# GELU in two instructions with the first output tile behind the first of them, and the general path as a loop over head groups

**Profiler page.** The page is one execution under the profiler, slowest core; times in us unless marked ns, Lnnn a source line. Parts: engine busy times, 40 slices in busy tenths (PEclk is TensorE's granted clock), DMA queues, the critical chain, the costliest instruction groups (busy, mean ns, idle before and its releaser), DMA issues.

```text
span 1487.1 us, 20712 instructions
## 1 busy us (share of the span) xinstructions
PE 1387.4 (93%) x8014; PEld 630.7 (42%) x8014; DVE 591.0 (40%) x1377; ACT 1096.3 (74%) x1354; POOL 47.4 (3%) x70
## 2 busy tenths in 40 slices
PE   7989989998679999999999998999999999999987
PEld 5668776786322223223223322322333333433347
DVE  5556675676730223313323231441441243144133
ACT  3544334445469999999999988889887798788843
POOL 2000000000110000000000000000000000000000
PEclk9999999999889999999999999999998999999999
DMA  9410001001385000000000353601000000000000
GB/s 302 158 46 1 1 0 57 1 12 41 117 160 90 23 12 12 26 28 23 26 26 14 45 118 48 155 29 46 14 12 15 22 12 12 22 15 1 5 11 15
DMA packets 35047, 66.05 MB, mean 44 GB/s; under 512 B 6202, under 2 KB 20092, under 8 KB 34204
## 3 DMA queue, kind: packets, MB, share of 16 engines
q1 hardware_dynamic: 29580, 43.24, 13.0%
q0 software_dynamic: 5360, 21.37, 3.9%
HBM read 42.70 MB, written 22.02 MB: 44 GB/s over the span
## 4 chain that ended last, share of the span: by engine, by line
PE 76%; ACT 13%; DVE 7%; issue 4%; DMA 1%; DVEq 0%; SPq 0%; ACTq 0%
PE PS L1461 25%; PE PS L1444 18%; ACT PX L992 10%; PE PS L1543 3%; PE PS L1511 2%; PE PS L1228 2%; PE PS L1231 2%; PE PS L1492 2%; PE PS L1241 2%; PE PS L1190 1%; PE PS L1191 1%; PE PS L1192 1%; PE PS L1526 1%; PE PS L1494 1%; PE PS L1493 1%
## 5 line engine op out<-in xcount | busy, mean ns | idle before, releaser
L992 ACT ACTIVATE PX<-PS 128x1024 f32<-128x1024 f32 (+1 forms) x928 | 880.0, 1101 | 123.7 <-PE PS L1444 84.5
L1461 PE MATMUL PS<-PX,V 128*32 128x512 f32 (+1 forms) x3712 | 501.8, 613 | 11.9 <-DVE OT L2126 8.0
L1444 PE MATMUL PS<-QST,stack 50*128 50x512 f32 (+1 forms) x1856 | 382.9, 472 | 18.8 <-issue 13.8
L1444 PEld LDWEIGHTS PS<-QST,stack 50*128 50x128 f32 (+1 forms) x1856 | 155.9, 186 | 410.8 <-ACT PX L992 332.5
L1461 PEld LDWEIGHTS PS<-PX,V 128*32 128x32 f32 (+1 forms) x3712 | 74.0, 108 | 161.7 <-issue 113.6
L2126 DVE COPY OT<-PS 128x512 f32<-128x512 f32 x32 | 22.1, 692 | 217.5 <-PE PS L1461 216.1
L823 ACT ACTIVATE PH<-PS 128x512 fp32r<-128x512 f32 (+1 forms) x52 | 31.2, 600 | 80.0 <-PE PS L1171 69.2
L1543 PE MATMUL PS<-W,HIDT 128*128 128x256 f32 x192 | 51.7, 415 | 9.7 <-ACT HIDT L976 9.7
L2161 DVE RECIPROCAL REC<-REC 128x256 f32<-128x256 f32 x30 | 52.6, 1753 | 1.0
L1543 PEld LDWEIGHTS PS<-W,HIDT 128*128 128x128 f32 x192 | 36.7, 201 | 35.3 <-issue 30.8
L841 ACT ACTIVATE TR<-PS,small 128x128 f32<-128x128 f32 x32 | 10.0, 364 | 51.1 <-PE PS L1231 51.1
(11 more groups left out here) (220 smaller groups left out, 1577.4 us busy)
## 6 DMA issues: line engine op xcount, KB each, us to landing
QST<-q_parts SPq DMA_DIRECT2D x192, 64.0 KB
q_parts<-PARTS POOLq DMA_DIRECT2D x16, 512.0 KB, 3.3
stack<-k_parts SPq DMA_DIRECT2D x24, 200.1 KB, 6.5
stack<-k_parts SPq DMA_DIRECT2D x18, 256.0 KB
k_parts<-KPARTS POOLq DMA_DIRECT2D x8, 512.0 KB, 3.2
v_cross<-V POOLq DMA_DIRECT2D x1, 3328.0 KB, 13.1
V<-v_cross SPq DMA_DIRECT2D x2, 1664.0 KB, 12.9
k_parts<-PARTS POOLq DMA_DIRECT2D x6, 512.0 KB, 3.4
```

The source lines that it names most:

```text
L992: act.activation(exp_place(a, h)[0:kr, :, :], PS[0:kr, slot:slot + 2, :], ACT.Exp, scale=SCALE).then_inc(at["exp"], 1)
L1444: ins = pe.matmul(PS[0:kr, score_slot(a, h) + jj, :], KST[a][lo:lo + NROW, pair, kt * P:kt * P + kr].bitcast(F32R), QST[lo:lo + NROW, pair ...
L1461: ins = pe.matmul(PS[32 * j:32 * j + 32, 6, :], V[0:kr, kt, 2 * (g // 2 * GH + j) + g % 2, :], exp_place(a, 2 * (c * steps + t) + j // 2)[ ...
```

**Old kernel.**

- median of 3 runs: 1489.96 us (1488.52 to 1492.16)
- profiled execution: 1488.8 us, span 1487.1 us
- mean granted TensorE clock: 0.969
- TensorE matmuls busy: 1387.4 us (93%)
- ScalarE busy: 1096.3 us (74%)
- VectorE busy: 591.0 us (40%)
- chain that ended last: TensorE 76%, ScalarE 13%, VectorE 7%, issue 4%
- instruction queues (q8, q14): 69 packets, 1.13 MB; 38 packets, 0.31 MB

**Reference program.**

```python
def _mha(q_in, kv_in, wq, bq, wk, bk, wv, bv, wo, bo):
    ...
    scores = jnp.einsum('bhqd,bhkd->bhqk', q, k) * HD ** (-0.5)
    p = jax.nn.softmax(scores, axis=-1)
    o = jnp.einsum('bhqk,bhkd->bhqd', p, v)
...
x = x + _mha(h, context, ca_wq, ...)
h = _layernorm(x, ln3_g, ln3_b)
h = jax.nn.gelu(h @ mlp_w1.T + mlp_b1, approximate=False) @ mlp_w2.T + mlp_b2
return x + h
```

**Patch.** The GELU over 128 x 4096 becomes two instructions over 128 x 2048; each waits for its own half of the hidden blocks, and each raises the semaphore. The "o" quarters 0 and 1 of a tile wait for the first, 2 and 3 for the second. All four quarters of the first output tile stand in step 37; the other three tiles have two quarters in every second step from 39 to 49. In the general path the loop over the four head groups becomes a loop of the program in place of unrolled code, for TensorE and VectorE; the keys of one group at a time are loaded to the first place of the stack, and loaded back at the end.

```diff
--- before.py
+++ after.py
@@ -67,7 +67,7 @@
 REST = [
     {"y": [6, 9, 12, 15], "h": [21, 24], "u": [27, 31, 38, 42], "n": [52, 56]},
     {"y": [5, 7, 9, 11], "h": [17, 18], "m": list(range(20, 28)) + list(range(29, 36)) + [35],
-     "o": [37, 37, 39, 39, 42, 42, 43, 43, 45, 45, 46, 46, 48, 48, 49, 49]},
+     "o": [37, 37, 37, 37, 39, 39, 41, 41, 43, 43, 45, 45, 47, 47, 49, 49]},
 ]
 
 LAST_REST = {"y": [5, 7, 9, 11], "h": [18, 19], "u": [22, 23, 24, 25], "n": [30, 31], "flag": [36], "w1": [42, 45]}
@@ -545,13 +545,14 @@
 
         for a in range(2):
             steps = GROUPS * NKS[a]
-            def load_q(c, g, s_to):
+            def load_q(c, g, s_to, place=None):
+                pair = 2 * (g if place is None else place)
                 for b, part in enumerate(QBLOCK):
                     rows = qd[a][part, g * GH * HD:(g + 1) * GH * HD, bass.ds(c * CHUNK, CHUNK)] \
                         .rearrange("(j two d) n -> two d j n", two=2, d=HD)
                     for odd in range(2):
                         at_ = odd * HALF + b * HD
-                        sp.dma_start(QST[at_:at_ + HD, 2 * g:2 * g + 2, :], rows[odd]).then_inc(s_to, 16)
+                        sp.dma_start(QST[at_:at_ + HD, pair:pair + 2, :], rows[odd]).then_inc(s_to, 16)
 
             def load_shift(c, g, s_to):
                 rows = sd[a][:, g * GH:(g + 1) * GH, bass.ds(c * CHUNK, CHUNK)] \
@@ -611,18 +612,29 @@
                 sp.wait_ge(A[a]["flag"], decision(f)[2])
                 bounded = sp.value_load(flag[0:1, f:f + 1], min_val=0, max_val=1)
 
+                def load_staged_keys(g):
+
+                    for b, part in enumerate(KBLOCK):
+                        rows = kd[a][part, g * GH * HD:(g + 1) * GH * HD, :] \
+                            .rearrange("(j two d) n -> two d j n", two=2, d=HD)
+                        for odd in range(2):
+                            at_ = odd * HALF + b * HD
+                            sp.dma_start(KST[a][at_:at_ + HD, 0:2, 0:KEYS[a]], rows[odd]).then_inc(G[f]["q"], 16)
+
                 def one(c):
                     for g in range(GROUPS):
-                        if g:
-
-                            sp.wait_ge(G[f]["max"], (c * GROUPS + g) * GH * TPC)
-                        load_q(c0 + c, g, G[f]["q"])
+                        sp.wait_ge(G[f]["max"], (c * GROUPS + g) * GH * TPC + 1)
+                        load_q(c0 + c, g, G[f]["q"], 0)
+                        load_staged_keys(g)
                     sp.wait_ge(G[f]["split"], c + 1)
                     sp.dma_start(sd[a][:, :, bass.ds((c0 + c) * CHUNK, CHUNK)].rearrange("r h n -> h r n"), Rp[:]) \
                         .then_inc(G[f]["stored"], 16)
 
                 with sp.If(bounded < 1):
 
+                    for i in range(len(s_kst[a])):
+                        ones = 2 if a == 0 and i in (0, CHUNKS, CHUNKS + 1, CHUNKS + 2) else 0
+                        sp.wait_ge(s_kst[a][i], 16 * (KLOADS + ones))
                     wait_parts_stored(sp, (1 + a) * CHUNKS + c0 + n)
                     sp.wait_ge(S["shift_stored"], 16 * (a * CHUNKS + c0 + n))
                     if f == 2:
@@ -636,6 +648,7 @@
                         with sp.Fori(0, n) as c:
                             one(c)
                     sp.wait_ge(G[f]["stored"], 16 * n)
+                    load_staged_keys(0)
                     if f < 2:
                         for g in range(GROUPS):
                             load_q(0, g, G[f]["q"])
@@ -972,8 +985,11 @@
 
             def gelu(q):
 
-                act.wait_ge(at["unit_taken"], HID // P * (q + 1))
-                act.activation(HIDT[:], HIDT[:], ACT.Gelu).then_inc(at["gelu"], 1)
+                w = HID // P // 2
+                for half in range(2):
+                    act.wait_ge(at["unit_taken"], HID // P * q + w * (half + 1))
+                    act.activation(HIDT[:, half * w:(half + 1) * w], HIDT[:, half * w:(half + 1) * w], ACT.Gelu) \
+                        .then_inc(at["gelu"], 1)
 
             def chunk(c, first):
                 for t in range(steps):
@@ -1375,22 +1391,20 @@
                 bounded = pe.value_load(flag[0:1, f:f + 1], min_val=0, max_val=1)
 
                 def one(c):
-                    for g in range(GROUPS):
-                        pe.wait_ge(G[f]["q"], 16 * QLOADS * (c * GROUPS + g + 1))
+                    with pe.Fori(0, GROUPS) as g:
+                        pe.wait_ge(G[f]["q"], (c * GROUPS + g) * (16 * (QLOADS + KLOADS)) + 16 * (QLOADS + KLOADS))
                         for j in range(GH):
+                            lo = (j % 2) * HALF
                             for tt in range(TPC):
-                                if g or j or tt:
-
-                                    pe.wait_ge(G[f]["max"], (c * GROUPS + g) * GH * TPC + j * TPC + tt)
-                                lo, pair = (j % 2) * HALF, 2 * g + j // 2
+                                pe.wait_ge(G[f]["max"], (c * GROUPS + g) * (GH * TPC) + (j * TPC + tt + 1))
                                 for b, (n, w) in enumerate(pieces(KEYS[a])):
                                     w += w % 2
                                     ins = pe.matmul(PS[:, b, 0:w],
-                                                    QST[lo:lo + ROWS, pair, tt * P:(tt + 1) * P].bitcast(F32R),
-                                                    KST[a][lo:lo + ROWS, pair, n:n + w].bitcast(F32R),
+                                                    QST[lo:lo + ROWS, j // 2, tt * P:(tt + 1) * P].bitcast(F32R),
+                                                    KST[a][lo:lo + ROWS, j // 2, n:n + w].bitcast(F32R),
                                                     start=True, stop=True)
                                 ins.then_inc(G[f]["scores"], 1)
-                    pe.wait_ge(G[f]["max"], (c + 1) * GROUPS * GH * TPC)
+                    pe.wait_ge(G[f]["max"], (c + 1) * (GROUPS * GH * TPC) + 1)
                     for tt in range(TPC):
                         ins = pe.matmul(PS[0:HEADS, 4, tt * P:(tt + 1) * P], sm(MX + tt * HEADS, HEADS),
                                         ident[:], start=True, stop=True)
@@ -1410,9 +1424,8 @@
                         with pe.Fori(0, n_chunks) as c:
                             one(c)
                     pe.wait_ge(G[f]["split"], n_chunks)
-                    if f < 2:
-
-                        pe.wait_ge(G[f]["q"], 16 * GROUPS * (QLOADS * n_chunks + QSLOADS))
+                    pe.wait_ge(G[f]["q"], 16 * (GROUPS * (QLOADS + KLOADS) * n_chunks + KLOADS
+                                                + (GROUPS * QSLOADS if f < 2 else 0)))
                 if f == 1:
                     pe.sem_inc(at["decided"], 1)
 
@@ -1537,8 +1550,8 @@
                 if kind == "n":
                     norm(3 * CHUNKS + q, CHUNK, 7, share(2))
                 if kind == "o":
-                    if first:
-                        pe.wait_ge(at["gelu"], q + 1)
+                    if part % 2 == 0:
+                        pe.wait_ge(at["gelu"], 2 * q + 1 + part // 2)
                     for k in share(HID // P):
                         ins = pe.matmul(PS[:, 7, 0:D], HIDT[:, k, i * P:(i + 1) * P], W2[:, k, :],
                                         start=(k == 0), stop=(k == HID // P - 1))
@@ -2091,13 +2104,14 @@
 
                 def one(c):
                     gch.base, gch.n = c, 0
-                    for g in range(GROUPS):
+                    with ve.Fori(0, GROUPS) as g:
                         for j in range(GH):
                             for tt in range(TPC):
-                                n = (c * GROUPS + g) * GH * TPC + j * TPC + tt
-                                ve.wait_ge(G[f]["scores"], n + 1)
-                                ve.tensor_reduce(sm(MX + tt * HEADS + g * GH + j), flat[:, 0:KEYS[a]], AX,
-                                                 ALU.max, negate=True).then_inc(G[f]["max"], 1)
+                                n = (c * GROUPS + g) * (GH * TPC) + (j * TPC + tt + 1)
+                                ve.wait_ge(G[f]["scores"], n)
+                                ve.tensor_reduce(small[:, bass.ds(g * GH + (MX + tt * HEADS + j), 1)],
+                                                 flat[:, 0:KEYS[a]], AX, ALU.max, negate=True) \
+                                    .then_inc(G[f]["max"], 1)
                                 ve.wait_ge(G[f]["max"], n + 1)
                     ve.wait_ge(G[f]["rows"], c + 1)
                     two([Rp[:, r, :] for r in range(NPART)], PS[0:HEADS, 4, :], gch).then_inc(G[f]["split"], 1)
@@ -2106,6 +2120,7 @@
                     ve.wait_ge(G[f]["stored"], 16 * (c + 1))
 
                 with ve.If(bounded < 1):
+                    ve.sem_inc(G[f]["max"], 1)
                     if f == 2:
                         one(0)
                     else:
```

**Effect.** The kernel now needs 1.5% less time.

The changed kernel takes 1467.16 us (median of 4 runs, 1464.29 to 1473.21), the kernel before 1491.06 us in the runs beside it. The ratio is 0.9846, interval 0.981 to 0.9882. Measured again with other kernels it takes 1472.79 us against 1489.63 us, ratio 0.9879, interval 0.9858 to 0.9899. So it is 17 to 24 us faster; the forecast was 7 us, a time of 1482.9 us.

A forecast was written before the change was run, and what follows sets the result against it. It took TensorE as the limit after each GELU, with 1.95 us for each of eight visits. Sum: 1490.0 - 5.85 (visits) + 0.3 (second instructions) - 1.5 (slow clock) is 1482.9 us, range 1477.5 to 1487.0 us.

The forecast's parts named there:

- That the smaller code of the general path, which isn't taken, gives little: At TensorE's skips of the general path: 4.68 us idle, mostly flag load and branch; little gain expected, tail 1 to 2 us each.
- One visit runs under the second half of the GELU, worth 1.95 us, three times: Second attention's GELUs: half the first output tile runs under the second half, leaving one visit fewer from step 39; 5.85 us saved.
- After the GELU TensorE is the limit: Second attention, steps after each GELU: TensorE needs 5.23 us over two steps, ScalarE's exps 1.88 us per step.
- The second instruction costs 0.1 us: ScalarE's GELU in the second attention: splitting it adds about 0.1 us, three times, 0.3 us in the sum.
- 1.5 us for spared slow clock: Around the GELUs: shorter TensorE idle time may spare slow clock (granted clock 0.90 around the first), 1.5 us in all.
- Four quarters behind the GELU might starve ScalarE for 3 us, three times: Step 37: four quarters at lower clock leave ScalarE without scores, even spacing regains nothing; about 1493 us; chance of slower 0.05.

**Why the prediction was right or wrong.**

It was wrong in size: 7 us forecast (1482.9 us, range 1477.5 to 1487.0), 23.9 us measured, and 16.8 us in a second measurement. The direction was right. In what follows a "visit" is the block of output work (the product behind the GELU) that TensorE does in one step, two quarters of an output tile unless said otherwise.

**That the smaller code of the general path, which isn't taken, gives little.** This step failed, and it is the main cause of the outcome: the sum had nothing for it. With the general path as a loop and nothing else changed the kernel took 1478.7 us against 1489.6 us, 10.9 us faster. Unrolling TensorE's copy again within the whole change cost 10.7 us (1483.5 against 1472.8 us, measured on two chips). The mechanism is one instruction: TensorE's conditional branch over the code it doesn't run took 4.0, 3.3 and 3.8 us before, 0.3 to 0.4 us after. TensorE stands between ScalarE and its next scores at each of the three places, and the chain of waits of the kernel before has a piece of "issue" at each (5.06, 4.30 and 3.02 us), so each branch was on the path that sets the end. The prediction saw the 4.68 us of idle time at the second skip and laid it mostly to the flag's load and the branch as such. The flag's making and load, with the short branch, are the 1.7 to 1.8 us that stay at the first two skips after; the rest was the branch over a long body, which went away.

What the branch waits for the record shows in part. About 1.1 us after the start of each of the three branches a 16 KB packet of an instruction queue (q8) begins, in the kernel before (1.11, 0.93 and 1.40 us) as in the kernel after (1.21, 1.07 and 1.16 us). The DMA view of 419 to 425 us, around the first branch (queue, kind: packets, MB, share of 16 engines), in the kernel before:

```profile
q1 hardware_dynamic: 344, 0.87, 73.6%
q8 instruction: 1, 0.02, 1.4%
```

and in the kernel after:

```profile
q1 hardware_dynamic: 366, 0.85, 65.4%
q8 instruction: 1, 0.02, 1.2%
```

The fetch takes 0.9 to 1.5 us. So the two kernels don't differ in that there is a fetch, but in whether the branch waits for it: a quick branch is over 0.7 us or more before the fetch begins, a slow one ends 1.4 to 1.8 us after it has landed. This holds for all 24 branches of the eight traces; with a body of half the size the two slow branches waited and the quick one did not. What the 1.4 to 1.8 us behind the landing are has no record, nor has which code the packet carries. That the slow branch waits for the code at its target, and the quick one finds it at hand, is therefore argued, not shown. The Trainium skill, "Runtime: NRT & Kernel Launch", section "Instruction fetch mechanics", says that instructions come in blocks of 16 KiB, 256 of them, and that a taken branch whose target isn't in the two blocks at hand forces a fetch before it goes on. These traces agree with it in the size of the packets (16,384 bytes) and in that the slow branches outlast their fetch. By that page of the Trainium skill, 256 instructions a block, and counting only a weight load and a matmul for each of the 64 matmuls of a head group (the waits come on top), the loop skips an estimated half block, a body of two groups one block and the unrolled path two; the branches came out never, two times in three and always slow. The same section of the Trainium skill gives TensorE room for 2048 instructions; were all of it filled ahead, no skip here should leave it, but a skip of an estimated 256 was slow twice in three, and the measurement decides.

**One visit runs under the second half of the GELU, worth 1.95 us, three times.** The amount is near, the reason is not, and that they come near is luck. It was taken that the split makes the room for the visit. With the new steps (four quarters behind the GELU, then two in every second step) and a single GELU instruction the kernel already took 1474.0 us, 4.7 us less than with the old steps and the loop. The whole change took 1.2 us less still, which is within the noise of measurements on two chips. With the split and the old steps it took 1479.6 us, no gain. The room was there before: after the GELU ScalarE has a table load of 1.28 us and four exps ahead, and TensorE was waiting for those exps. Putting four quarters of output work there instead of two delayed the next visit by 0.47 us and took 1.9 us out of the steps where TensorE is the limit. The even spacing gained the rest: where two steps without a visit followed one with a visit TensorE had to wait for ScalarE, 0.3 us. Per GELU that is 1.75 us at full clock (40.6 to 38.8 us from the GELU's start to the last visit's end).

**After the GELU TensorE is the limit.** Right. A pair of steps, one with a visit and one without, takes 5.24 us in the kernel after as before (5.23 us), and the rows show no wait of its matmuls in it.

**The second instruction costs 0.1 us.** Right: 3.71 us for both against 3.62 us.

**1.5 us for spared slow clock.** Not shown as such. The granted clock around the first GELU was 0.90 over 53.5 us before, and the stretch from the GELU's start to the last visit's end took 44.4 us there. But with the loop alone, one GELU instruction and the old steps, the clock was full behind all three GELUs; the spells of half clock (1.2 GHz) moved without the change that was to spare them. The kernel after has one behind its first GELU and none behind its second. What the split does is to make a spell at this place cheaper. With four quarters at half clock behind a single GELU ScalarE waited 1.78 us, and the stretch took 40.5 us; with the split it took 38.8 us in a spell of the same length and 38.4 us without. In the profiled executions this gave the whole change 4.2 us over the three stretches against a single GELU with the new steps, and 4.0 us of it were lost again behind the second and the third stretch, where the clock was low for longer. Windows of 12 us around the first and second GELU of the kernel after (busy of each engine, then PEclk, DMA share, GB/s):

```profile
1118.00:1130.00 12.00, 10.46 (x56) 5.38 (x52) 1.40 (x3) 11.50 (x10) 0.33 (x1) 0.86 0.04 8
1247.00:1259.00 12.00, 9.55 (x57) 4.60 (x54) 0.93 (x3) 11.94 (x11) 0.54 (x1) 1.00 0.15 43
```

**Four quarters behind the GELU might starve ScalarE for 3 us, three times.** It did not come: ScalarE waited 0.30 us at full clock, 1.8 us in the slow spell without the split.

The sum, from medians: 10.9 us for the loop, 4.7 us for the new steps, and 1.2 us as the rest up to the 16.8 us of the whole. The first two are shown; the third is a remainder and not clear of noise. With the general path unrolled again the two GELU parts together gave 6.1 us, near the 4.7 and 1.2 us. The 7 us that the first measurement has on top were not explained: its granted clock was higher (0.9775 against 0.973 in the second), and two measurements of the same kernel agree only within their intervals.

**What to carry to other kernels.**

Code that is never executed costs time when an engine on the critical path has to jump over it: look for a conditional branch of microseconds in the engine's own queue wherever the chain of waits says "issue", and try a shorter skipped body. When a long instruction of one engine makes a gap in another, ask first how much work that engine can take before the queue behind it runs dry; filling it may need no split at all. A wait that merely ends earlier, with nothing to put in, gives nothing.

**What the runs showed of the hardware.**

- A taken branch on TensorE over the general path cost 0.31 to 0.37 us or 3.3 to 4.1 us; nothing in between was seen in the 24 branches of eight traces. Six of six were slow over four head groups unrolled, two of three over two groups, none of fifteen over one.
- In all 24 a 16 KB instruction packet began 0.9 to 1.5 us after the branch's start. The quick branches were over by then; the slow ones ended 1.4 to 1.8 us after it had landed.
- The price does not go with the distance: over nearly the same body of two groups the three branches took 3.93, 0.34 and 3.68 us.
- The spells of half clock moved with the branches, both ways. Behind the third skip such a spell followed in the three traces with a slow branch there and in none of the five with a quick one; from the branch's end to the next GELU it took 88.4 to 89.6 us against 86.1 to 86.2 us. But from the end of the second branch to the third it took 108.0 us in the two traces where the second was slow and 111.4 to 111.5 us in the six where it was quick. Between the kernel before and that with the loop alone the stretches behind the three skips changed by 1.1 us less, 3.4 us more and 2.2 us less, which leaves the 10.1 us of the branches nearly as they are. A window of 7 us behind the third skip, in the kernel before:

```profile
1043.00:1050.00 7.00, 6.73 (x32) 2.02 (x28) 3.23 (x5) 4.91 (x6) 0.00 (x0) 0.54 0.00 0
```

and in the kernel after; PEclk stands behind POOL's busy time, 0.54 against 1.00:

```profile
1035.00:1042.00 7.00, 6.33 (x43) 2.11 (x42) 3.40 (x6) 6.44 (x8) 0.00 (x0) 1.00 0.18 48
```
